# Half-angle features, with the inverse of the denominators taken by GpSimd as a power

**Trace summary.** The page is one execution under the profiler, slowest core; times in us unless marked ns, Lnnn a source line. Parts: engine busy times, 40 slices in busy tenths (PEclk is TensorE's granted clock), DMA queues, the critical chain, the costliest instruction groups (busy, mean ns, idle before and its releaser), DMA issues. The chain is left out here.

```text
span 6418.8 us, 227467 instructions
## 1 busy us (share of the span) xinstructions
PE 5554.2 (87%) x82516; PEld 3410.8 (53%) x82516; DVE 5771.8 (90%) x8140; ACT 4559.4 (71%) x17241; POOL 3506.7 (55%) x3471
## 2 busy tenths in 40 slices
PE   7988888889888888888888888888759949999999
PEld 3555555555555555455555555455423337777776
DVE  7999999999999999999999999999946687777776
ACT  7888888888888888888888888888713633333333
POOL 3466666666666666666666666666640023333332
PEclk9999999989999999999999999999869979999999
DMA  2333333333333333233333333333340023333332
GB/s 44 94 105 93 98 96 95 90 95 104 100 103 96 97 96 96 88 95 98 105 101 99 96 96 97 89 95 101 97 122 0 0 59 84 86 92 91 86 90 75
DMA packets 651349, 568.72 MB, mean 89 GB/s; under 512 B 553072, under 2 KB 574832, under 8 KB 616208
## 3 DMA queue, kind: packets, MB, share of 16 engines
q1 hardware_dynamic: 613264, 284.51, 18.9%
q10 hardware_dynamic: 36864, 268.45, 11.6%
HBM read 384.76 MB, written 67.24 MB: 70 GB/s over the span
## 5 line engine op out<-in xcount | busy, mean ns | idle before, releaser
L724 ACT ACTIVATE prob<-SC,row_max 128x64 f32<-128x64 f32 x6144 | 1841.8, 337 | 423.5 <-DVE row_max L1065 415.5
L845 POOL TENSOR_TENSOR prob<-prob,row_rec 128x512 f32<-128x512 f32 x768 | 800.6, 1042 | 1413.3 <-DVE row_rec L1073 1405.0
L724 ACT ACTIVATION_READ_ACCUMULATOR prob<-SC,row_max 128x1 f32 x6144 | 1393.1, 229 | 0.0
L1057 DVE FIND_INDEX8 nbr<-top,dist 128x8 uint16<-128x1024 f32 x1024 | 1236.2, 1220 | 0.0
L1050 DVE MAX8 top<-dist 128x8 f32<-128x1024 f32 x1024 | 1192.1, 1206 | 1.6
L1052 DVE MATCH_REPLACE8 dist<-top,dist 128x1024 f32<-128x1024 f32 x768 | 925.4, 1210 | 0.0
L588 PE MATMUL SC<-k_bd,q_t 128*64 128x256 f32 x6144 | 906.3, 419 | 0.0
L609 PE MATMUL PT<-ident,prob 128*128 128x128 f32 x3072 | 503.9, 289 | 463.6 <-ACT prob_t L731 462.8
L609 PEld LDWEIGHTS PT<-ident,prob 128*128 128x128 f32 x3072 | 374.5, 148 | 941.6 <-issue 909.9
L1721 ACT ACTIVATE dense<-DM 128x512 f32<-128x512 f32 x512 | 305.6, 597 | 745.6 <-PE DM L1680 745.0
L1829 DVE TENSOR_TENSOR d_oh_a<-lo,iota_a 128x4096 bf16<-128x4096 bf16 x256 | 583.8, 2291 | 237.8 <-PE DM L1680 237.3
(11 more groups left out here) (195 smaller groups left out, 9805.5 us busy)
## 6 DMA issues: line engine op xcount, KB each, us to landing
low_all<-low_scratch ACTq DMA_DIRECT2D x256, 1024.0 KB, 5.1
k_bd<-k_t SPq DMA_DIRECT2D x3072, 16.0 KB, 1.9
placed<-compact SPq DMA_DIRECT2D x256, 192.0 KB, 3.9
ctx<-in_ctx SPq DMA_DIRECT2D x32, 512.0 KB, 4.0
mask<-in_mask SPq DMA_DIRECT2D x32, 512.0 KB, 6.7
xb<-in_x SPq DMA_DIRECT2D x32, 512.0 KB, 3.4
x_scratch<-xb SPq DMA_DIRECT2D x32, 512.0 KB, 4.7
y_scratch<-y_b SPq DMA_DIRECT2D x32, 512.0 KB, 4.7
```

The costliest lines, as they stand in the source:

```text
L724: last = act.activation(prob[:, s % 4, g * CHUNK:(g + 1) * CHUNK], SC[:, s % 2, g * CHUNK:(g + 1) * CHUNK], ACT.Exp, bias=row_max[:, s % 2 ...
L845: pool.tensor_tensor(pr, pr, row_rec[:, r % 2, :].unsqueeze(2).to_broadcast([128, 8, CHUNK]), ALU.mult).then_inc(normed, 1)
L1057: last = dve.max_index(nbr[:, uu % BPB, t, k * 8:(k + 1) * 8], best, row)
```

**Starting point.**

- median of 3 runs: 6427.92 us
- the profiled execution: 6420.67 us
- its span: 6418.8 us
- VectorE (DVE) busy: 5771.8 us, 90%
- TensorE (PE) busy: 5554.2 us, 87%
- ScalarE (ACT) busy: 4559.4 us, 71%
- GpSimd (POOL) busy: 3506.7 us, 55%

**Computes.**

```python
rel = pts[bidx, idx] - pts[:, :, None, :]
xr, yr, zr = (rel[..., 0], rel[..., 1], rel[..., 2])
sxy2 = xr * xr + yr * yr
r2 = sxy2 + zr * zr
rho = jnp.sqrt(jnp.maximum(r2, TINY))
sxy = jnp.sqrt(jnp.maximum(sxy2, TINY))
deg_r = r2 < TINY
deg_p = sxy2 < TINY
theta = jnp.arctan2(jnp.where(deg_r, 0.0, zr), jnp.where(deg_r, 1.0, sxy))
phi = jnp.arctan2(jnp.where(deg_p, 0.0, yr), jnp.where(deg_p, 1.0, xr))
sph = jnp.stack([rho, theta, phi], axis=-1)
feat = jnp.concatenate([sph, sph - jnp.mean(sph, axis=-1, keepdims=True)], axis=-1)
```

**Change tried.** Each angle is now taken as twice an arctangent of a half angle: the opposite leg over the sum of the adjacent leg's magnitude and the hypotenuse. That sum is the denominator. GpSimd forms it and raises it to the power -1, in place of VectorE's maximum, reciprocal, minimum and comparison, which go. The third square root that this needs is taken with the other two; the octant corrections shrink to one sign and one half turn. The factor 2 is put into the weights of the first small layer, once. The links of the features lie at offsets 34 to 47.

```diff
-APART_AT, R2_AT, YX_AT, ABS_AT, RATIO_AT, ANGLE_AT, TURN_AT, SPH_AT = 34, 36, 39, 41, 42, 44, 46, 47
+APART_AT, SQUARE_REL_AT, R2_AT, ROOT_AT, LEGS_AT, ACROSS_AT, BASE_AT, INVERSE_AT = 34, 35, 36, 38, 39, 41, 42, 43
+RATIO_AT, ANGLE_AT, TURN_AT, SPH_AT, SPH_OUT_AT = 44, 44, 45, 46, 47
...
 # ScalarE
-                    act.activation(ay[:, :, :], yy[:, :, :], ACT.Abs)
-                    act.activation(ax[:, :, :], xx[:, :, :], ACT.Abs).then_inc(abs_ready, 1)
...
-                    act.activation(turn[:, :, :], flag[:, :, :], ACT.Identity, scale=-2.0, bias=1.0)
-                    act.activation(quarter[:, :, :], flag[:, :, :], ACT.Identity, scale=float(np.pi / 2))
...
 # GpSimd
+                v = lagging(i, s, BASE_AT)
+                if v is not None:
+                    b = i * BPB + v
+                    pool.wait_ge(sides_ready, START + b + 1)
+                    pool.wait_ge(across_ready, START + b + 1)
+                    pool.tensor_tensor(base[:, :, :], sides[:, 1:3, :], sides[:, 2:4, :], ALU.add).then_inc(base_ready, 1)
...
-                    pool.tensor_tensor(xx[:, :, :], xx[:, :, :], degen[:, :, :], ALU.add).then_inc(yx_ready, 1)
...
+                v = lagging(i, s, INVERSE_AT)
+                if v is not None:
                     b = i * BPB + v
-                    pool.wait_ge(least_ready, START + b + 1)
-                    pool.tensor_tensor(ratio[:, :, :], ratio[:, :, :], big[:, :, :], ALU.mult).then_inc(ratio_ready, 1)
+                    pool.wait_ge(base_ready, START + b + 1)
+                    pool.tensor_tensor(base[:, :, :], base[:, :, :], powers[:, 1:2].unsqueeze(1).to_broadcast([128, 2, NF]), ALU.pow).then_inc(inverse_ready, 1)
+                v = lagging(i, s, RATIO_AT)
+                if v is not None:
+                    b = i * BPB + v
+                    pool.wait_ge(inverse_ready, START + b + 1)
+                    pool.tensor_tensor(ratio[:, :, :], legs[:, :, :], base[:, :, :], ALU.mult).then_inc(ratio_ready, 1)
...
-                    pool.tensor_tensor(angle[:, :, :], angle[:, :, :], turn[:, :, :], ALU.mult).then_inc(turn_step, 1)
...
-                    pool.tensor_tensor(angle[:, :, :], angle[:, :, :], quarter[:, :, :], ALU.add).then_inc(turn_step, 1)
...
-                    pool.tensor_tensor(sph[:, :, :], angle[:, :, :], down_sign[:, :, :], ALU.mult).then_inc(sph_ready, 1)
...
 # VectorE
-                v = lagging(i, s, RATIO_AT)
-                if v is not None:
-                    b = i * BPB + v
-                    dve.wait_ge(abs_ready, START + b + 1)
-                    dve.tensor_tensor(big[:, :, :], ax[:, :, :], ay[:, :, :], ALU.max).then_inc(big_step, 1)
-                    dve.wait_ge(big_step, START + b + 1)
-                    alone(dve)
-                    dve.reciprocal(big[:, :, :], big[:, :, :])
-                v = lagging(i, s, RATIO_AT + 1)
-                if v is not None:
-                    dve.tensor_tensor(ratio[:, :, :], ax[:, :, :], ay[:, :, :], ALU.min)
-                    dve.tensor_tensor(flag[:, :, :], ay[:, :, :], ax[:, :, :], ALU.is_gt).then_inc(least_ready, 1)
...
 # the weights of the first small layer
+            link(dve.tensor_scalar(v1[:, :, 1:3], v1[:, :, 1:3], HALF_ANGLES, None, ALU.mult))
...
+    out["powers"] = np.tile(np.array([-0.5, -1.0], np.float32), (128, 1))
```

More of the change, by code:

```diff
@@ L49 @@
 LINKS = 7
-TABLE_LINKS, SELECT_LINKS, TURN_LINKS = 4, 3, 4
+TABLE_LINKS, SELECT_LINKS, R2_LINKS = 4, 3, 3
 LOW_AT, TABLE_AT, HIGH_AT, OWN_AT = 4, 5, 11, 12
@@ L55 @@
 HOT_AT, FETCH_AT, SELECT_AT = 8, 10, 12
-APART_AT, R2_AT, YX_AT, ABS_AT, RATIO_AT, ANGLE_AT, TURN_AT, SPH_AT = 34, 36, 39, 41, 42, 44, 46, 47
-TAIL = SPH_AT + 1
+APART_AT, SQUARE_REL_AT, R2_AT, ROOT_AT, LEGS_AT, ACROSS_AT, BASE_AT, INVERSE_AT = 34, 35, 36, 38, 39, 41, 42, 43
+RATIO_AT, ANGLE_AT, TURN_AT, SPH_AT, SPH_OUT_AT = 44, 44, 45, 46, 47
+TAIL = SPH_OUT_AT + 1
 GROUPS = 32
@@ L176, in attention_and_neighbours @@
         b_out = sb("b_out", [128, LAYERS])
-        pow_half = sb("pow_half", [128, 1])
+        powers = sb("powers", [128, 2])
         iota_p = sb("iota_p", [128, 1])
@@ L224, in attention_and_neighbours @@
         r2 = sb("r2", [128, 2, NF])
-        r2m = sb("r2m", [128, 2, NF])
-        root = sb("root", [128, 2, NF])
+        r2m = sb("r2m", [128, 3, NF])
+        sides = sb("sides", [128, 4, NF])
         good = sb("good", [128, 2, NF])
[L228 to L231, removed]
+        legs = sb("legs", [128, 2, NF])
+        signs = sb("signs", [128, 2, NF])
         angle = sb("angle", [128, 2, NF])
-        hot, ay, ax, flag, sph = low_all, r2, r2m, r2, angle
-        turn, quarter, down_sign, left_sign, left_half = good, degen, yy, xx[:, 1, :], xx[:, 0, :]
+        hot, ratio, base = low_all, apart[:, 0:2, :], sqr[:, 0:2, :]
+        across, turn, left_half = r2[:, 0, :], r2[:, 1, :], good[:, 0, :]
         PJ = ps("PJ", [128, 2, 512])
@@ L301, in attention_and_neighbours @@
         good_ready = sem("good_ready")
-        root_ready = sem("root_ready")
-        degen_ready = sem("degen_ready")
+        legs_ready = sem("legs_ready")
+        sides_ready = sem("sides_ready")
+        across_ready = sem("across_ready")
+        sign_step = sem("sign_step")
         signs_ready = sem("signs_ready")
[L305 to L309, removed]
+        base_ready = sem("base_ready")
+        turn_ready = sem("turn_ready")
+        inverse_ready = sem("inverse_ready")
         ratio_ready = sem("ratio_ready")
         angle_ready = sem("angle_ready")
-        turn_step = sem("turn_step")
+        flip_step = sem("flip_step")
         sph_ready = sem("sph_ready")
@@ L317, in attention_and_neighbours @@
         CONSTS = [(ident, dram["ident"]), (pick3, dram["pick3"]), (two_chunks, dram["two_chunks"]),
-                  (neg3, dram["neg3"]), (half_neg, dram["half_neg"]), (pow_half, dram["pow_half"]), (iota_p, dram["iota_p"]), (iota8, dram["iota8"]), (turns, dram["turns"])]
+                  (neg3, dram["neg3"]), (half_neg, dram["half_neg"]), (powers, dram["powers"]), (iota_p, dram["iota_p"]), (iota8, dram["iota8"]), (turns, dram["turns"])]
         NCONST = len(CONSTS) + 4 * LAYERS
@@ L498, in step @@
                             sp.dma_start(own[32 * q:32 * q + 32, c, :, :], mine[row, q:q + 1].broadcast_to([32, NT, GROUPS])).then_inc(own_in, 16)
-                v = lagging(i, s, SPH_AT)
+                v = lagging(i, s, SPH_OUT_AT)
                 if v is not None:
                     b = i * BPB + v
-                    sp.wait_ge(root_ready, START + b + 1)
                     sp.wait_ge(sph_ready, START + b + 1)
                     alone(sp)
-                    sp.dma_start(dram["sph"][0][b], root[:, 0, :]).then_inc(sph_out, 16)
+                    sp.dma_start(dram["sph"][0][b], sides[:, 0, :]).then_inc(sph_out, 16)
                     for c in range(2):
-                        sp.dma_start(dram["sph"][1 + c][b], sph[:, c, :]).then_inc(sph_out, 16)
+                        sp.dma_start(dram["sph"][1 + c][b], angle[:, c, :]).then_inc(sph_out, 16)
             all_steps(sp, step)
@@ L757, in step @@
                     load_low(i, at[0], at[1] + 2)
-                v = lagging(i, s, APART_AT + 1)
+                v = lagging(i, s, SQUARE_REL_AT)
                 if v is not None:
@@ L761, in step @@
                     act.activation(sqr[:, :, :], apart[:, :, :], ACT.Square).then_inc(sqr_ready, 1)
-                v = lagging(i, s, R2_AT + 2)
+                v = lagging(i, s, ROOT_AT)
                 if v is not None:
                     b = i * BPB + v
-                    act.wait_ge(good_ready, START + b + 1)
+                    act.wait_ge(r2_ready, START + b + 1)
                     act.wait_ge(sph_out, START + b * 48)
-                    act.activation(root[:, :, :], r2m[:, :, :], ACT.Sqrt).then_inc(root_ready, 1)
@@ L768, in step @@
-                v = lagging(i, s, ABS_AT)
-                if v is not None:
-                    act.wait_ge(yx_ready, START + i * BPB + v + 1)
-                    act.activation(ay[:, :, :], yy[:, :, :], ACT.Abs)
-                    act.activation(ax[:, :, :], xx[:, :, :], ACT.Abs).then_inc(abs_ready, 1)
-                v = lagging(i, s, ABS_AT + 1)
+                    act.activation(sides[:, 0:3, :], r2m[:, :, :], ACT.Sqrt).then_inc(sides_ready, 1)
+                v = lagging(i, s, ACROSS_AT)
@@ L774, in step @@
                 if v is not None:
                     b = i * BPB + v
[L776 to L780, removed]
@@ L781, in step @@
-                v = lagging(i, s, RATIO_AT + 2)
-                if v is not None:
-                    act.wait_ge(least_ready, START + i * BPB + v + 1)
-                    act.activation(turn[:, :, :], flag[:, :, :], ACT.Identity, scale=-2.0, bias=1.0)
-                    act.activation(quarter[:, :, :], flag[:, :, :], ACT.Identity, scale=float(np.pi / 2))
+                    act.wait_ge(legs_ready, START + b + 1)
```

(54 more changed lines are left out.)

**Outcome.** The kernel now needs 37.3% more time.

The changed kernel takes 8829.46 us (median of 4 runs, 8825.19 to 8834.38) against 6429.97 us before: 1.3733 times as long, 95% interval 1.3709 to 1.3757. That is 2,400 us more, or 75.0 us for each of the 32 batches.

The account below looks back on a forecast made before the run. The prediction took VectorE to bound the attention stage; GpSimd's 102 us power, less 9 us of slack and 6.4 us saved, added 87 us a batch, 2,780 us over 32 batches, giving about 9,200 us, range 6,215 to 9,350 us.

Parts of the forecast that it names:

- VectorE's pace bounds the stage: Attention stage: VectorE sets the pace, busy 3572 of 3700 us, with a step of 6.14 us and a batch about 147 us.
- the four durations that go: VectorE, attention stage: four wide operations leave, 3.35 + 1.42 + 0.68 + 0.69 = 6.14 us a batch, about 6.4 with waits.
- a power has one price per column: GpSimd, attention stage: if each column costs 0.2 us, 512 columns take about 102 us in one piece.
- the competing case: GpSimd's power pipelined over columns like the plain multiply, 1.04 us for 512; about 6,225 us; chance of any faster result 0.34.
- two steps of slack: Attention stage: 12.3 us, less about 3 us of GpSimd's own work, absorb some 9 us of the power.
- the normalisation behind it would end the stall: GpSimd's next normalisation stands behind the power and VectorE's reciprocal two steps on waits for it; 93 us stall a batch.
- The sum: Attention stage: 93 us stall less 6.4 us saved is 87 us a batch, 2,780 us over 32, giving about 9,200 us.
- the saving: VectorE, attention stage: about 6.4 us a batch, 32 x 6.4 = 206 us, all on the bound.
- the full stall: Attention stage: each batch stalls for 102 - 9 = 93 us while GpSimd raises 512 columns to a power.
- The other side: GpSimd's power stays under the 9 us of slack, VectorE's saving shows whole, about 6,225 us; chance of any faster result 0.34.

**Why the prediction was right about the direction, and where its sum was off.**

The main cause of the measured outcome is the price of GpSimd's power: 159.4 ns for each column, 81.95 us for the 128x512 denominators of a batch, in a stage that had about 148 us for all of a batch's work (4741 / 32). With that one operation turned into a multiply by a constant, in the same place and without the inverse, the kernel took 6300.5 us in place of 8829.5; with VectorE's reciprocal in its place it took 6318.2 us; with the power on half the columns, 41.15 us, it took 7519.1 us.

- **That VectorE's pace bounds the stage, and that the change takes work off it**, was right: before, VectorE was idle for only 222 of 4741 us there. The size was not. The prediction added the four durations that go, with their waits, to 6.4 us a batch, 206 us in all. VectorE's busy time fell by 167 us, 5.2 us a batch. The four durations come to 196 us. Of the 29 us between, some 22 are overlap: the records of neighbouring instructions overlap, so durations add up to more than the time that they take. The other 7 are left where the comparison that writes `low_all` took 19 us longer (347.1 to 366.5 us), for a reason that no run shows, and the remaining instructions some 12 us less. With the multiply only 126 us of the stage came back (4741 to 4615 us): VectorE's busy time fell by the same 167 us, but its idle time grew by 41.5, chiefly by its wait for ScalarE's exponentials (8.4 us before, 50.1 us then), behind an arctangent that had come to stand in the same step as its ratio.
- **That a power has one price per column, and would stand as one block in GpSimd's order of work**, was right, and carries the outcome. The price was mis-sized: 0.2 us a column, 102 us in all, from two single instances (0.53 us for one column, 0.73 us for two); measured were 159.4 ns and 81.95 us. A difference between two instances is a thin basis for 512 columns. Taken from the attention stage's 64 powers of one column before, with a median of 573 ns, the step to the two columns' 732 ns is 159 ns, or 81 us; in the changed kernel the same two instances differ by 168 ns. But it told the order of magnitude: the competing case, a loop as fast as a plain multiply, would have been 1.07 us.
- **That two steps of slack would absorb 9 us of the block, and that the normalisation behind it would end the stall**, was wrong. VectorE waited 80.9 us of the 82, because ScalarE had stopped first, at the arctangent that needed the ratio, and brought the exponentials late. The prediction followed only the chain by which the engines trade probabilities, not the features' own chain through ScalarE. With ScalarE's arctangent moved two steps on, the kernel took 8650.1 us and VectorE waited for the normalisation, 72.2 us at the longest: the predicted slack is there (82.0 - 72.2 = 9.8 us) and the changed kernel did not use it.
- **The sum.** 9,200 us were forecast and 8,829 measured. A batch lost 93 us of stall less 6.4 by the forecast, and 80.25 us of VectorE's idle time less 5.2 by the traces ((2790.4 - 222.4) / 32 and 167 / 32), 75.0 us in all. The power was 20 us too dear; the slack, some 7 us too large, and the saving, 1.2 us too large, worked the other way and leave a difference of about 12 us a batch. So part of the nearness is luck: errors of opposite sign cancelled in part. The range, 6,215 to 9,350 us, reached from the saving alone to the full stall, so that the time lies in it says little.
- **The other side**, about 6,225 us if the power were as cheap as a multiply, was tried with the multiply and gave 6300.5 us, longer by the part of the saving that did not come back.

The Trainium skill, GPSIMD Engine Reference, section 3.1, states about 2.6 cycles an element at 1.2 GHz for a plain operation of two inputs, from which 1.1 us for 512 columns is an estimate; this case's multiply agrees with 1.07 us. The power is 76 times that (81,952 / 1,073 ns), so a plain operation's price says nothing of it. The Trainium skill, GPSIMD Engine Reference, section 4.1, sends elementwise additions, multiplications and maxima to VectorE, as GpSimd is about twice as slow with two inputs. This case's inverse, another operation, points the same way and much further, with 3.34 us on VectorE against 81.95 us on GpSimd.

Spreading the power over many steps in small pieces was not tried. GpSimd's busy time in the changed stage, 5568 us, is more than the 4741 us that the stage took before, so pieces of the same total would still have left it longer.

**What to carry to other kernels.**

Ask first what one more column of an operation costs: the narrow instances that a kernel already has, of different widths, give a first figure before anything is built. The step from one column to two came out between 159 and 199 ns here, by the instances chosen, so compare several. An operation that is cheap on one column can cost 82 us on 512. An engine that is idle a third of the time, as GpSimd was in the stage before (3065 of 4741 us busy), still can't take a block that is longer than the slack of its neighbours, and that slack is the shortest over all chains that leave the block: look for every engine whose next instruction in order needs the result, not only for the buffers. Work taken off the bounding engine came back here at less than the sum of its durations: 126 us of 196.

**What the runs showed of the hardware that was not expected.**

GpSimd's power took the same time in every batch, whatever its numbers: the 32 instances over 128x512 took 81,952 to 81,958 ns, and those over half the columns 41,150 to 41,156 ns. VectorE's reciprocal of the same shape took 3.34 us, 25 times less.

After the stall above TensorE ran slower for a while. Busy time of TensorE (PE) and its granted clock around it (stretch, length, busy (instructions), clock as a share of full speed, DMA share, GB/s):

```profile
3035.00:3046.00 11.00, 10.37 (x137) 1.00 0.09 24
3046.00:3128.00 82.00, 1.79 (x26) 0.53 0.01 2
3128.00:3140.00 12.00, 10.48 (x132) 0.50 0.26 90
3140.00:3200.00 60.00, 54.70 (x779) 1.00 0.47 139
```

The clock was full before the stall, fell in it to half (1.2 of 2.4 GHz), stayed there for the first 12 us of new work, and was full again in the next stretch. In the first step after the stall the scores' matmuls took 1.97 us, against 1.08 us in the last one before it. That this lower clock lengthened the kernel doesn't show: VectorE's wait for the scores over the stage was no longer than before (84.7 against 96.2 us), nor was the matmuls' busy time (4035.5 against 4053.9 us).
